# Sink attention with fp32 products: v and the scales kept in fp32, and three of a batch's four blocks projected between the pairs

## The chip, the core and the metric

The kernel runs on one core of one Trainium2 chip. The metric is the device time of one execution in microseconds: 1691.36 us, the median of three runs (1690.72 to 1691.65). The core has five engines with a queue each, in which instructions run in the order written: TensorE (PE, with its weight loads as PEld), VectorE (DVE), ScalarE (ACT), GpSimd (POOL) and SyncE (SP). They wait for each other by semaphores (`wait_ge`, `then_inc`).

## The reference

A half-step of a mixture-of-experts layer with sink attention (`ffn`), then a window and linear attention layer with an MLP, then the `ffn` half-step again with the same weights, on x of 4 batches, 512 tokens, 128 channels, all in fp32. The change lies in the sink attention, so it runs twice in an execution:

```python
h = _rmsnorm(x, attn_norm_w)
qkv = h @ qkv_w + qkv_b                      # 16 heads of q, 4 of k and of v, DH = 64
q = _apply_rope(q, sin, cos)
k = _apply_rope(k, sin, cos)
logits = jnp.einsum('bhqd,bhkd->bhqk', q, k) / math.sqrt(DH)
mask = (j > i) | (i - j > WINDOW)            # WINDOW = 128
logits = jnp.where(mask, -jnp.inf, logits)
lse = jax.nn.logsumexp(logits, axis=-1, keepdims=True)
denom_log = jnp.logaddexp(lse, attn_sink.reshape(1, H, 1, 1))
attn = jnp.exp(logits - denom_log)
y = jnp.einsum('bhqk,bhkd->bhqd', attn, v)
x = x + (y @ proj_w + proj_b)
```

## The kernel before

`sink_attention` runs over 4 batches (`b`), each of 4 blocks of 128 queries (`blk`), each of 8 pairs of heads. `n` counts a batch's 32 pairs, `m = n // 2` its 16 couples of pairs. A pair holds two heads of one key-value head. A block sees its own 128 keys and the 128 before (`keys(blk)` is 256, and 128 for block 0).

A batch has two stages. In **products** (L736) TensorE makes ten chunks of q and k, two fp32 products of 512 columns each (L733, L734), and the values (L752). VectorE, ScalarE and GpSimd rotate the chunks and split them into an fp16 high and low part. In **pairs** every engine has a loop over `n`:

- TensorE: `turn(n)` turns the pair's probabilities into `turned[n % 2]` (L796). On odd `n`, `score(m)` makes the scores two couples ahead: a mask product of 512 columns in each of two banks (L775), then six groups of two fp16 products (L780). `mix(n - 1)` multiplies the split probabilities with the split values, three fp16 products of 65 columns for each head and each 128 keys (L816). The 65th column is ones, so it gives the row's sum.
- VectorE: `row_max` (L503) reduces the scores of the next pair, `part_probs` (L510) makes the low part of the turned probabilities, `take` (L519) copies the mixed values out every second pair. At the end of a block stand `sink_terms` and `scales`.
- ScalarE: `exps` (L655, two heads), `round_probs` (L670), the fp16 high part, and the copies of y (L621).
- GpSimd: `scale_heads` (L597) multiplies a block's outputs with their scale, 1024 columns in one instruction.

The finished y of a block is turned by TensorE in two halves (`turn_y`, L719), copied to `yT` and projected (`project`, L726). For blocks 0 and 1 (`EARLY = 2`) this stands between the pairs of the block after. For blocks 2 and 3 it stands in the next batch's products, at the chunks in `TURNS` and `PROJECTS`. After the last batch nothing is left to lie beside it.

All orders are written out by hand; there is no planner. What couples the engines: `turn(n)` waits for the exponentials of `n` and for `part_probs(n - 2)`, `mix(n)` for `part_probs(n)`, `exps(n)` for `turn(n - 2)`, since `probs` has two buffers. The same kernel has another attention, `window_and_linear` (tiles `l_...`), whose pairs have three buffers of probabilities.

## Time and profile before

| | |
|---|---|
| median of three runs | 1691.36 us |
| the profiled execution | 1692.92 us |
| its span, first to last instruction | 1691.1 us |
| PE busy | 1208.6 us, 71% |
| DVE busy | 1114.1 us, 66% |
| ACT busy | 825.1 us, 49% |
| POOL busy | 692.8 us, 41% |
| mean granted TensorE clock | 0.862 |

Busy time counts an instruction from start to end. Two instructions of one engine overlap at their ends, and matmuls are pipelined, so the distance from one start to the next is what an instruction takes of its engine. The page's sum for an engine is a mean over stages with different limits. The sink attention fills about 30 to 383 us of the span and once more about 1030 to 1388 us.

### The profile page before, as it was taken

To read this page: it belongs to the slowest core of one execution; us is meant where nothing else is said; L and a number is where in the kernel's file an instruction comes from. 1 tells how busy PE (TensorE), PEld (TensorE's weight loads), DVE (VectorE), ACT (ScalarE), POOL (GpSimd) and SP (SyncE) were. 2 spreads that over 40 slices of the span, in tenths; PEclk is the share of its full clock that TensorE was granted. 3 is DMA by queue.
4 is the path that set the end of the run, shared out by engine and by line. 5 is a ranking of instruction groups with operands and counts; after the bars stand their busy time and mean duration, and the time that the engine had idled before them with its cause. 6 is when DMAs were issued, how large, how long until landed. Compare 5 with 4: busy or idle time off the path is not lost. (4 is left out here: it accounts for less than half of the span.)

```text
span 1691.1 us, 32304 instructions
## 1 busy us (share of the span) xinstructions
PE 1208.6 (71%) x10195; PEld 826.5 (49%) x10196; DVE 1114.1 (66%) x3286; ACT 825.1 (49%) x1993; POOL 692.8 (41%) x746
## 2 busy tenths in 40 slices
PE   3799999983478707878787675899999963688500
PEld 1465656662266503646464452566666652466300
DVE  4887878866745436777768645888888857555322
ACT  1565656662444305757576631656565652444200
POOL 0714141410277556464734002533333300577475
PEclk9899999995599957989898887899999985799855
DMA  3500000000043710010100000000000000244622
GB/s 104 190 2 2 2 1 2 2 2 25 18 98 100 77 33 22 17 26 14 26 14 14 2 0 0 1 2 2 1 2 2 2 1 25 52 99 96 59 53 65
DMA packets 59901, 53.00 MB, mean 31 GB/s; under 512 B 13426, under 2 KB 51956, under 8 KB 59764
## 3 DMA queue, kind: packets, MB, share of 16 engines
q0 software_dynamic: 10240, 20.99, 7.8%
q1 hardware_dynamic: 47588, 29.16, 5.9%
q8 instruction: 80, 1.31, 0.3%
q10 hardware_dynamic: 1936, 1.07, 0.2%
q14 instruction: 57, 0.47, 0.1%
HBM read 33.36 MB, written 15.73 MB: 29 GB/s over the span
## 5 line engine op out<-in xcount | busy, mean ns | idle before, releaser
L655 ACT ACTIVATE f_probs<-bank,f_neg_max 128x256 f32<-128x256 f32 (+1 forms) x512 | 200.8, 450 | 61.5 <-DVE f_neg_max L503 60.5
L597 POOL TENSOR_TENSOR f_y<-f_raw,f_scale 128x1024 f32<-128x1024 f32 x32 | 60.8, 1902 | 381.0 <-DVE f_scale L539 381.0
L1135 POOL DMA_INDIRECT f_tile_rows<-rows,f_tile_tokens x192 | 183.6, 956 | 51.6 <-issue 49.9
L510 DVE TENSOR_TENSOR f_p_low<-bank,f_p_high 128x512 f16<-128x512 f32 (+1 forms) x256 | 157.9, 617 | 34.2 <-ACT f_p_high L670 33.3
L503 DVE TENSOR_REDUCE f_neg_max<-bank 128x2 f32<-128x512 f32 (+1 forms) x256 | 156.7, 615 | 2.7 <-PE bank L780 2.7
L670 ACT ACTIVATE f_p_high<-bank 128x512 f16<-128x512 f32 (+1 forms) x256 | 140.8, 550 | 35.7 <-PE bank L796 33.1
L796 PE MATMUL bank<-const,f_probs 128*128 128x128 f32 x896 | 151.6, 287 | 4.5 <-ACT f_probs L655 3.3
L1219 DVE COPY f_tile_actT<-bank 128x128 f32<-128x128 f32 x192 | 56.0, 292 | 136.6 <-PE bank L1183 131.6
L816 PE MATMUL bank<-f_v_low,f_p_high 128*128 128x65 f16 x896 | 111.5, 197 | 44.7 <-DVE f_p_low L510 44.4
L1178 PE MATMUL bank<-w_up,f_tile_rowsT 128*128 x384 | 134.0, 432 | 0.1
L1203 ACT ACTIVATE f_tile_rowsT<-bank,col 128x128 f32<-128x128 f32 x192 | 70.6, 368 | 121.8 <-PE bank L1171 116.5
L1753 ACT ACTIVATE l_probs<-l_probs,l_neg_max 128x256 f32<-128x256 f32 (+1 forms) x256 | 108.2, 474 | 37.0 <-DVE l_neg_max L1526 36.7
L816 PEld LDWEIGHTS bank<-f_v_low,f_p_high 128*128 128x128 f16 x896 | 82.8, 98 | 84.1 <-DVE f_p_low L510 62.5
L816 PE MATMUL bank<-f_v_high,f_p_low 128*128 128x65 f16 x896 | 110.1, 196 | 0.0
L816 PE MATMUL bank<-f_v_high,f_p_high 128*128 128x65 f16 x896 | 109.0, 195 | 0.0
L1171 PE MATMUL bank<-const,f_tile_rows 128*128 128x128 f32 x192 | 60.7, 316 | 64.5 <-DMA f_tile_rows<-rows,f_tile_tokens 57.0
L796 PEld LDWEIGHTS bank<-const,f_probs 128*128 128x128 f32 x896 | 99.0, 144 | 9.9 <-ACT f_probs L655 9.0
L1526 DVE CUSTOM_DVE_ANT_0 l_probs<-bank,const_bf 128x256 f32<-128x256 f32 (+1 forms) x256 | 87.1, 386 | 23.9 <-PE bank L1881 23.3
L733 PE MATMUL bank<-f_hT,w_qk 128*128 128x512 f32 x160 | 88.3, 634 | 11.8 <-DVE f_rope_b L472 9.6
L470 DVE SCALAR_TENSOR_TENSOR f_rope_a<-bank,qk_bias,const 128x512 f32<-128x512 f32 x80 | 59.6, 744 | 49.9 <-PE bank L734 49.4
L1894 PE MATMUL bank<-const,l_probs 128*128 128x128 f32 x448 | 77.6, 292 | 18.2 <-ACT l_probs L1753 17.8
L581 POOL TENSOR_TENSOR f_k_low<-f_rope_a,f_k_high 128x512 f16<-128x512 f32 x16 | 18.5, 1157 | 173.8 <-ACT f_k_high L633 173.8
(294 smaller groups left out, 3354.5 us busy)
## 6 DMA issues: line engine op xcount, KB each, us to landing
expert_rows<-f_tile_y SPq DMA_DIRECT2D x192, 64.0 KB
w_up<-in_L_ffn_W_up SPq DMA_DIRECT2D x2, 2048.0 KB, 11.9
f_tile_rows<-rows,f_tile_tokens POOLq DMA_INDIRECT x192, 2.7
rows<-f_rms_rows SPq DMA_DIRECT2D x8, 256.0 KB, 2.6
l_own_a<-l_dup SPq DMA_DIRECT2D x16, 128.0 KB, 2.3
l_fetched_rows<-expert_rows,l_slots POOLq DMA_INDIRECT x64, 2.5
f_c_rows<-expert_rows,route_slot POOLq DMA_INDIRECT x64, 2.5
out_dram<-x SPq DMA_DIRECT2D x1, 1024.0 KB, 5.1
```

Source lines behind the costliest of these rows:

```text
L503: dve.tensor_reduce(at, scores[n % 4][:, 0:2 * w].rearrange("p (h k) -> p h k", h=2), AX.X, ALU.max, negate=True).then_inc(maxed, 1)
L510: dve.tensor_tensor(p_low[:, n % 2, 0:m // P, :], turned[n % 2][:, 0:m].rearrange("p (j q) -> p j q", q=P), p_high[:, n % 2, 0:m // P, :], ...
L655: last = act.activation(probs[:, n % 2, h, 0:w], scores[n % 4][:, h * w:(h + 1) * w], ACT.Exp, bias=neg[:, blk, col:col + 1])
L670: act.activation(p_high[:, n % 2, 0:m // P, :], turned[n % 2][:, 0:m].rearrange("p (j q) -> p j q", q=P), ACT.Copy).then_inc(p_rounded, 1)
L733: pe.matmul(ba[:, :], g.w_qk[:, ch, :], hT[:, :], start=True, stop=True)
L796: last = pe.transpose(turned[n % 2][:, at:at + P], probs[:, n % 2, h, j * P:(j + 1) * P], ident)
L816: last = pe.matmul(av[:, q * VW:(q + 1) * VW], p[:, n % 2, h * nk + j, :], vv[at], start=j == 0 and i == 0, stop=j == nk - 1 and i == 2)
L1135: pool.indirect_dma_start(out=rows[:, j, :], out_offset=None, in_=g.rows_dram, in_offset=bass.IndirectOffsetOnAxis(ap=idx[:, j:j + 1], axi ...
L1178: pe.matmul(b_up[(r8 - 1) % 2][:, 0:2 * DFF], rowsT[:, (r8 - 1) % 2, :], up, start=True, stop=True).then_inc(upped, 1)
L1526: last = dve.tensor_tensor_reduce(out=probs[:, n % 3, h, 0:w], in0=scores[n % 2][:, h * w:(h + 1) * w], in1=mask, scale=-1.0, scalar=3.0e3 ...
L1753: last = act.activation(probs[:, n % 3, h, 0:w], probs[:, n % 3, h, 0:w], ACT.Exp, scale=-1.0, bias=neg[:, blk, pr, h:h + 1])
L1894: last = pe.transpose(turned[n % 2][:, at:at + P], probs[:, n % 3, h, j * P:(j + 1) * P], c.ident)
```

## The change

- Masks and row maxima. The mask products (L775) go. `row_max` becomes two `tensor_tensor_reduce` a pair, which add the mask to the scores, write the negated result to `probs` and give the negated maximum. They wait for `turn(n - 2)`, as they now write `probs`.
- Exponentials. `exps` works in place on `probs` and sums its rows on the way (`accum_out`), so the column of ones goes.
- Probabilities and values stay fp32. `part_probs` and `round_probs` become one copy of a pair into `probsT`, which has four buffers. ScalarE copies pairs with `n % 4 == 1`, VectorE the others. The values are no longer split.
- `mix(m)` takes a couple of pairs at once. The values are the stationary operand (64 columns), the turned probabilities the moving one (128 columns), in fp32. The two heads of a group write partitions 0 to 63 and 64 to 127 of `av`, so y comes out already turned. It stands two couples after its turn instead of one pair after.
- Scales. GpSimd only spreads a block's scales over 64 columns (`spread_scales`), TensorE turns the spread scales (`turn_y`), and VectorE multiplies them with `raw` (`scale_y`) instead of ScalarE's copy. `take` moves to ScalarE and copies two couples at once.
- `EARLY = 3`: block 2's projection, too, stands between the pairs, and only block 3's in the next batch's products.

```diff
...
-        v_high = sb("v_high", [P, BPS, KVH, VW], F16)
-        v_low = sb("v_low", [P, BPS, KVH, VW], F16)
-        p_high = sb("p_high", [P, 2, 4, P], F16)
-        p_low = sb("p_low", [P, 2, 4, P], F16)
+        v = sb("v", [P, BPS, KVH, DH])
+        probsT = sb("probs_T", [P, 4, 4, P])
...
-        raw = sb("raw", [P, 2, HEADS, VW])
-        y = sb("y", [P, BPS, HEADS, DH])
+        sums = sb("sums", [P, 2, HEADS])
+        raw = sb("raw", [P, 2, QCH, P])
+        spread = sb("spread", [P, 2, HEADS, DH])
...
-        EARLY = 2
-        TURNS = {2: (4,), 3: (5,), 5: (6,), 6: (7,)}
-        PROJECTS = {4: 2, 8: 3}
+        EARLY = 3
+        TURNS = {3: (6,), 4: (7,)}
+        PROJECTS = {6: 3}
...
+                def scale_y(b, j):
+                    dve.wait_ge(y_turned, b * NH + j + 1)
+                    dve.wait_ge(taken, b * NH + j + 1)
+                    if j % 2 == 0 and j:
+                        dve.wait_ge(projected, b * BPS + j // 2)
+                    src = misc if j < 2 * EARLY else av
+                    dve.tensor_tensor(yT[:, 4 * (j % 2):4 * (j % 2) + 4, :], src[:, :].rearrange("p (j q) -> p j q", q=P),
+                                      raw[:, j // 2 % 2, 4 * (j % 2):4 * (j % 2) + 4, :], ALU.mult).then_inc(yT_ready, 1)
...
-                        at = neg[:, blk, 4 * k + half:4 * k + 4:2]
-                        dve.tensor_reduce(at, scores[n % 4][:, 0:2 * w].rearrange("p (h k) -> p h k", h=2),
-                                          AX.X, ALU.max, negate=True).then_inc(maxed, 1)
-                    def part_probs(n):
+                        mask = c.first[:, 0:w] if blk == 0 else c.band[:, 0:w]
+                        for h in range(2):
+                            col = 4 * k + half + 2 * h
+                            last = dve.tensor_tensor_reduce(out=probs[:, n % 2, h, 0:w], in0=scores[n % 4][:, h * w:(h + 1) * w], in1=mask,
+                                                            scale=-1.0, scalar=3.0e38, op0=ALU.add, op1=ALU.min,
+                                                            accum_out=neg[:, blk, col:col + 1])
+                        last.then_inc(maxed, 1)
+                    def copy_probs(n):
                         m = 2 * keys(n // PAIRS)
-                        dve.wait_ge(p_rounded, b * NP + n + 1)
-                        dve.tensor_tensor(p_low[:, n % 2, 0:m // P, :], turned[n % 2][:, 0:m].rearrange("p (j q) -> p j q", q=P),
-                                          p_high[:, n % 2, 0:m // P, :], ALU.subtract).then_inc(p_parted, 1)
-                    def take(m):
-                        blk, k = divmod(m, PAIRS // 2)
-                        dve.wait_ge(mixed, b * NP + 2 * m + 2)
-                        if k == 0 and blk >= 2:
-                            dve.wait_ge(y_ready, b * BPS + blk - 1)
-                        dve.tensor_copy(raw[:, blk % 2, 4 * k:4 * k + 4, :],
-                                        av[:, 0:4 * VW].rearrange("p (h e) -> p h e", e=VW)).then_inc(taken, 1)
+                        dve.wait_ge(p_turned, b * NP + n + 1)
+                        if n >= 4:
+                            dve.wait_ge(mixed, b * NM + n // 2 - 1)
+                        dve.tensor_copy(probsT[:, n % 4, 0:m // P, :],
+                                        turned[n % 2][:, 0:m].rearrange("p (j q) -> p j q", q=P)).then_inc(copied_v, 1)
...
-                        if n >= 3 and n % 2:
-                            take((n - 3) // 2)
-                        if 0 <= n - 1 < NP:
-                            part_probs(n - 1)
+                        if 0 <= n - 1 < NP and not by_scalar(n - 1):
+                            copy_probs(n - 1)
...
-                def scale_heads(b):
-                    for blk in range(BPS):
-                        pool.wait_ge(scaled, b * BPS + blk + 1)
-                        pool.tensor_tensor(y[:, blk, :, :], raw[:, blk % 2, :, 0:DH],
-                                           scale[:, blk % 2, :].unsqueeze(2).broadcast_to([P, HEADS, DH]), ALU.mult).then_inc(y_ready, 1)
+                def spread_scales(b):
+                    for blk in range(b * BPS, (b + 1) * BPS):
+                        pool.wait_ge(scaled, blk + 1)
+                        if blk >= 2:
+                            pool.wait_ge(y_turned, 2 * blk - 2)
+                        pool.tensor_copy(spread[:, blk % 2, :, :], scale[:, blk % 2, :].unsqueeze(2).broadcast_to([P, HEADS, DH])).then_inc(spread_out, 1)
...
-                            last = act.activation(probs[:, n % 2, h, 0:w], scores[n % 4][:, h * w:(h + 1) * w], ACT.Exp,
-                                                  bias=neg[:, blk, col:col + 1])
+                            last = act.activation(probs[:, n % 2, h, 0:w], probs[:, n % 2, h, 0:w], ACT.Exp, scale=-1.0,
+                                                  bias=neg[:, blk, col:col + 1], accum_out=sums[:, blk % 2, col:col + 1])
...
+                    def take(i):
+                        act.wait_ge(mixed, b * NM + 2 * i + 2)
+                        blk = b * BPS + i // 2
+                        if i % 2 == 0 and blk >= 2:
+                            act.wait_ge(yT_ready, 2 * blk - 2)
+                        act.activation(raw[:, blk % 2, 4 * (i % 2):4 * (i % 2) + 4, :], av[:, :].rearrange("p (j q) -> p j q", q=P),
+                                       ACT.Copy).then_inc(taken, 1)
+                    for n in range(NP + 3):
                         if n < NP:
                             exps(n)
-                        if 0 <= n - 1 < NP:
-                            round_probs(n - 1)
+                        if 0 <= n - 1 < NP and by_scalar(n - 1):
+                            copy_probs(n - 1)
+                        if n >= 7 and n < NP and n % 4 == 3 or n == NP + 2:
+                            take((n - 7) // 4 if n < NP else NH - 1)
...
-                        for bank in banks:
-                            pe.matmul(bank[:, 0:2 * w], ident_bf, mask, start=True, stop=False)
                         for h in range(2):
                             for i, (q, kk) in enumerate(((q_low, k_high), (q_high, k_low), (q_high, k_high))):
                                 for half, bank in enumerate(banks):
                                     rows = slice(half * DH, (half + 1) * DH)
                                     last = pe.matmul(bank[:, h * w:(h + 1) * w], q[rows, 2 * k + h, blk * P:(blk + 1) * P],
-                                                     kk[rows, k // 2, (blk + 1) * P - w:(blk + 1) * P], start=False, stop=h == 1 and i == 2)
+                                                     kk[rows, k // 2, (blk + 1) * P - w:(blk + 1) * P], start=i == 0, stop=i == 2)
...
+                            sem, count = taken_out(n - 2)
+                            pe.wait_ge(sem, b * per_batch(n - 2) + count)
...
+                    def mix(m):
+                        blk, k = divmod(m, PAIRS // 2)
+                        for n in (2 * m, 2 * m + 1):
+                            sem, count = taken_out(n)
+                            pe.wait_ge(sem, b * per_batch(n) + count)
+                        if m == 0:
+                            pe.wait_ge(v_added, b * 2 + 2)
+                        if m % 2 == 0 and m:
+                            pe.wait_ge(taken, b * NH + m // 2)
                         nk = keys(blk) // P
-                        kv = 2 * (k >= 2) + half
                         for h in range(2):
-                            q = 2 * h + half
+                            at = (2 * (k % 2) + h) * P
                             for j in range(nk):
-                                at = (slice(None), blk - nk + 1 + j, kv, slice(None))
-                                for i, (p, vv) in enumerate(((p_high, v_low), (p_low, v_high), (p_high, v_high))):
-                                    last = pe.matmul(av[:, q * VW:(q + 1) * VW], p[:, n % 2, h * nk + j, :], vv[at],
-                                                     start=j == 0 and i == 0, stop=j == nk - 1 and i == 2)
+                                for half in range(2):
+                                    rows = slice(half * DH, (half + 1) * DH)
+                                    last = pe.matmul(av[rows, at:at + P], v[:, blk - nk + 1 + j, 2 * (k >= 2) + half, :],
+                                                     probsT[:, (2 * m + half) % 4, h * nk + j, :], start=j == 0, stop=j == nk - 1)
...
-                        if n >= 1:
-                            mix(n - 1)
+                        if n >= 4 and n % 2 == 0:
+                            mix(n // 2 - 2)
+                        if n == NP + 1:
+                            mix(NM - 1)
...
-                        j = n % PAIRS - 4
+                        j = n % PAIRS - 3
                         if n > PAIRS and n < NP and n // PAIRS - 1 < EARLY:
-                            if j in (0, 1):
-                                turn_y(b, 2 * (n // PAIRS - 1) + j)
-                            if j == 2:
+                            if j in (0, 2):
+                                turn_y(b, 2 * (n // PAIRS - 1) + j // 2)
+                            if j == 4:
...
```

Three places of the order are shown, where the engines wait or are waited for. `bank` is PSUM, `f_probs` the probabilities, `f_p_high`, `f_p_low` and `f_v_high`, `f_v_low` the split operands, `f_probs_T` and `f_v` the new ones, `const_bf` the masks.

TensorE, in the middle of a block's pairs (blocks 1 to 3), from one turn to the second after it, before:

```order
L796 MATMUL bank<-const,f_probs 128x128 x4
L816 MATMUL bank<-f_v_low,f_p_high 128x65
L816 MATMUL bank<-f_v_high,f_p_low 128x65
L816 MATMUL bank<-f_v_high,f_p_high 128x65
...
L796 MATMUL bank<-const,f_probs 128x128 x4
L775 MATMUL bank<-const_bf 128x512 x2
L780 MATMUL bank<-f_k_high,f_q_low 128x256 x2
L780 MATMUL bank<-f_k_low,f_q_high 128x256 x2
L780 MATMUL bank<-f_k_high,f_q_high 128x256 x2
...
L816 MATMUL bank<-f_v_low,f_p_high 128x65
```

The same place now, at the first turn of scales of a block:

```order
L793 MATMUL bank<-const,f_probs 128x128 x4
L776 MATMUL bank<-f_k_high,f_q_low 128x256 x2
L776 MATMUL bank<-f_k_low,f_q_high 128x256 x2
L776 MATMUL bank<-f_k_high,f_q_high 128x256 x2
...
L718 MATMUL bank<-const,f_spread 128x128 x4
L793 MATMUL bank<-const,f_probs 128x128 x4
L812 MATMUL bank<-f_probs_T,f_v 64x128 x8
L793 MATMUL bank<-const,f_probs 128x128 x4
```

The mask products are gone, and the two groups of twelve products of 65 columns of a couple have become one of eight products of 128 columns, behind every second turn.

ScalarE in the pairs of one block, before:

```order
L655 ACTIVATE f_probs<-bank,f_neg_max 128x256 x2
L670 ACTIVATE f_p_high<-bank 128x512
L621 ACTIVATE f_yT<-bank 128x512
L655 ACTIVATE f_probs<-bank,f_neg_max 128x256 x2
L670 ACTIVATE f_p_high<-bank 128x512
L661 ACTIVATE f_sink_exps<-f_sink_args 128x32
```

ScalarE now:

```order
L649 ACTIVATE f_probs,f_sums<-f_probs,f_neg_max 128x256 x2
L671 ACTIVATE f_raw<-bank 128x512
L649 ACTIVATE f_probs,f_sums<-f_probs,f_neg_max 128x256 x6
L662 ACTIVATE f_probs_T<-bank 128x512
L649 ACTIVATE f_probs,f_sums<-f_probs,f_neg_max 128x256 x2
```

Of four pairs ScalarE now copies one and takes two couples once; the exponentials read and write `f_probs` and give `f_sums`.

VectorE in block 1's pairs, before:

```order
L503 TENSOR_REDUCE f_neg_max<-bank 128x2
L519 COPY f_raw<-bank 128x260
L510 TENSOR_TENSOR f_p_low<-bank,f_p_high 128x512
L503 TENSOR_REDUCE f_neg_max<-bank 128x2
L510 TENSOR_TENSOR f_p_low<-bank,f_p_high 128x512
```

VectorE now:

```order
L518 ISA f_probs,f_neg_max<-bank,const_bf 128x256
L518 ISA f_neg_max 128x1
L518 ISA f_probs,f_neg_max<-bank,const_bf 128x256
L518 ISA f_neg_max 128x1
L528 COPY f_probs_T<-bank 128x512
L465 TENSOR_TENSOR f_yT<-bank,f_raw 128x512
```

One reduction a pair has become two, each with a read of its accumulator; the copies out of `av` are gone, and the products with the scales have come in.

## Rows read from the trace of the kernel before

**Rows 1.** ScalarE's timeline, the sink exponentials at each block's end: start us, us, instruction
```profile
159.96 0.23 ACT L661 ACTIVATE f_sink_exps<-f_sink_args 128x32 f32<-128x32 f32 x1
...
174.90 0.22 ACT L661 ACTIVATE f_sink_exps<-f_sink_args 128x32 f32<-128x32 f32 x1
...
190.44 0.22 ACT L661 ACTIVATE f_sink_exps<-f_sink_args 128x32 f32<-128x32 f32 x1
...
203.54 0.23 ACT L661 ACTIVATE f_sink_exps<-f_sink_args 128x32 f32<-128x32 f32 x1 [0.36 <-DVE f_sink_args L529]
```

**Rows 2.** What PE waited for, 160 to 245.2 us: total us, times, longest
```profile
PE bank L816 <- DVE f_p_low L510: 4.9, 7, 2.0
PE bank L733 <- DVE f_rope_b L472: 1.0, 1, 1.0
```

**Rows 3.** TensorE's timeline, one couple of pairs in block 2
```profile
175.87 0.63 PE L796 MATMUL bank<-const,f_probs 128*128 128x128 f32 x4
...
176.71 0.63 PE L796 MATMUL bank<-const,f_probs 128*128 128x128 f32 x4
177.18 0.59 PE L775 MATMUL bank<-const_bf 128*128 128x512 bf16 x2
177.71 0.28 PE L780 MATMUL bank<-f_k_high,f_q_low 64*128 64x256 f16 x2
...
178.84 0.63 PE L796 MATMUL bank<-const,f_probs 128*128 128x128 f32 x4
```

**Rows 4.** TensorE's timeline a projection and what follows it
```profile
171.88 2.05 PE L726 MATMUL bank<-w_proj,f_yT 128*128 128x128 f32 x16
173.77 0.60 PE L796 MATMUL bank<-const,f_probs 128*128 128x128 f32 x4
```

**Rows 5.** All engines' timeline in the other attention, one pair
```profile
861.48 0.42 DVE L1526 CUSTOM_DVE_ANT_0 l_probs<-bank,const_bf 128x256 f32<-128x256 f32 x1
861.61 0.90 ACT L1753 ACTIVATE l_probs<-l_probs,l_neg_max 128x256 f32<-128x256 f32 x2
...
861.62 0.65 PE L1911 MATMUL bank<-l_probs_T,l_vv 128*32 128x128 f32 x16
861.83 0.08 DVE L1526 DVE_READ_ACCUMULATOR2_ANT l_neg_max<- 128x1 f32 x1
...
862.19 0.39 PE L1881 MATMUL bank<-l_own_a,l_dup 128*128 128x256 f16 x2
862.41 0.58 ACT L1763 ACTIVATE l_probs_T<-bank 128x512 f32<-128x512 f32 x1
```

**Rows 6.** ScalarE's timeline, squares with a sum of their row
```profile
1388.28 0.31 ACT L917 ACTIVATE f_square<-u 128x128 f32<-128x128 f32 x1
1388.49 0.19 ACT L917 ACTIVATION_READ_ACCUMULATOR f_square<-u 128x1 f32 x1
1388.71 0.31 ACT L917 ACTIVATE f_square<-u 128x128 f32<-128x128 f32 x1
```

**Rows 7.** VectorE's timeline in block 1, and one scaling on GpSimd
```profile
98.68 0.43 DVE L519 COPY f_raw<-bank 128x260 f32<-128x260 f32 x1
99.03 0.68 DVE L510 TENSOR_TENSOR f_p_low<-bank,f_p_high 128x512 f16<-128x512 f32 x1
99.63 0.68 DVE L503 TENSOR_REDUCE f_neg_max<-bank 128x2 f32<-128x512 f32 x1
...
279.52 1.90 POOL L597 TENSOR_TENSOR f_y<-f_raw,f_scale 128x1024 f32<-128x1024 f32 x1 [13.62 <-DVE f_scale L539]
```

**Rows 8.** TensorE's timeline after the last pair of the last batch
```profile
367.68 0.64 PE L796 MATMUL bank<-const,f_probs 128*128 128x128 f32 x4
...
380.67 2.05 PE L726 MATMUL bank<-w_proj,f_yT 128*128 128x128 f32 x16 [0.69 <-ACT f_yT L621]
```

**Rows 9.** Busy time and granted clock (the column after POOL) by stretch
```profile
190.50:203.50 13.00, 11.45 (x171) 8.55 (x166) 11.40 (x27) 9.82 (x24) 1.90 (x1) 1.00 0.00 1
231.50:245.20 13.70, 11.32 (x124) 7.56 (x118) 10.47 (x27) 8.84 (x29) 1.16 (x1) 0.75 0.01 2
```

133 lines of the change are left out of this document (51 added, 82 removed).

## The prediction

> **What bounds the kernel now.** I took the views in this order: the timeline of one engine to find a period, the waits of TensorE to see whether it is the one that ends last, the timeline of TensorE inside that period for the price of each step, and then the other attention of this kernel for the operations that the sink attention does not have yet.
>
> ScalarE's sink exponentials mark the ends of a batch's blocks [rows 1]. Block 1 takes 174.90 - 159.96 = 14.94 us, block 2 15.54, block 3 13.10. In the whole batch TensorE waits 4.9 us for the low parts of the probabilities and 1.0 us in the products [rows 2], so it is nearly always at work. One couple of pairs in block 2 goes from 175.87 to 178.84, 2.97 us [rows 3]: a turn is 177.18 - 176.71 = 0.47, a turn with a mix 0.84, so a mix is 0.37; the masks 0.53; the scores with a mix 1.13, so the scores alone 0.76. The sum 2 x 0.47 + 2 x 0.37 + 0.53 + 0.76 is 2.97, without a gap. A block has four couples and, if a finished block is projected beside it, two turns of y (0.47 each) and a projection of 1.89 [rows 4]: 4 x 2.97 + 2.83 = 14.7. Blocks 1 and 2 stand 0.2 and 0.8 above it. Block 3, with nothing beside it, has 11.9 us of TensorE in 13.10. VectorE is close behind: 0.60 for a reduction or a low part, 0.35 for a take [rows 7], hence 2.75 in a couple. So TensorE sets the pairs, and VectorE would be next.
>
> **TensorE, part by part.** The masks go, 0.53 a couple. The two mixes go, 0.74. The new mix of a couple is eight fp32 products of 128 columns with 64 stationary columns, which the sink attention has nowhere. Bounds from the nearest rows: a projection is eight fp32 products of 128 columns, one after the other, in 1.89, so 0.24 each [rows 4]. If the halves of partitions don't run side by side, the mix takes 1.9. The other attention has eight such products on quarters (32 columns each): from 861.62 the next product starts at 862.19, 0.57 us later [rows 5]. Quarters therefore run four at a time (2 x 0.24 = 0.48, and an end). Halves run at best two at a time; 0.57 is the lower end, as the moving columns are as many and fewer lie side by side. I take 4 x 0.24 = 0.95, which is the rate of rows 4 with the concurrency of rows 5. A couple becomes 2.97 - 0.53 - 0.74 + 0.95 = 2.65.
>
> The Trainium skill has a rule that speaks against this ("TensorE: Matmul & The Clock Gate", Part 3, The mechanism): weight loads overlap running matmuls only where the row groups differ. The column halves share all rows, so by it the loads would stand between the products, and the mix would come to the serial end. The quarters of rows 5 share all rows too and ran four at a time, so the trace disagrees with it.
>
> **ScalarE.** Two exponentials in place take 862.41 - 861.61 = 0.80 [rows 5]. Each now has a read of its accumulator behind it. The only such reads last 0.19; they begin 0.10 before the square ends, and the next square, which waits for the read, begins 0.22 after it [rows 6]. Nothing waits between our reads and the next exponential, so the same overlap leaves about 0.10 (0.19 - 0.10, rounded up). The ends are 0 (it hides wholly) and 0.22. A copy of 512 columns is 0.58 long [rows 5], or 0.49 with that overlap taken off. Of these a couple now has one, a copy or a take, instead of two. That is 4 x 0.50 + 0.49 = 2.5 a couple, 10.1 a block: below TensorE.
>
> **VectorE.** A reduction with the mask and its read go from 861.48 to 861.83, 0.35 [rows 5], two a pair 0.70. A copy of 512 columns out of PSUM has no row; the copy of 260 takes 0.35 and the difference of 512 takes 0.60 [rows 7]; I take 0.60, the ends are 0.35 and 0.70. A block has 8 x 0.70 + 6 x 0.60 + 2 x 0.60 for `scale_y` + about 1.2 for sinks, scales and adding = 11.6: below TensorE, not far.
>
> **The new ring.** A reduction now writes `probs` and waits for the turn two pairs before. Turn 0.63 [rows 3], two reductions and the last read 0.78, two exponentials with reads 1.1, back to the turn: 2.5 a couple against 2.65. It fits, with little to spare. Two places don't fit. After a block's end VectorE puts the scales (some 0.8) and the adding between two reductions: by following the queues from the last turn of the block, turn 3 of the next comes 0.7 late. And `take` on ScalarE waits for the mix of the turn before, behind which the next exponentials stand; beside a turn of y that costs 0.1. So 0.8 a block.
>
> **Sum of a batch.** Blocks 1 and 2: 4 x 2.65 + 2.83 + 0.8 = 14.2 each; block 3 has two turns beside it, and its projection comes after its mark: 10.6 + 0.9 + 0.8 = 12.3. Together 40.7 against 43.58: 2.9 less. Products between two batches: the turns of block 2 gone (-0.9), its projection stays in that stretch, the last two mixes 1.9 instead of 0.75 (+1.15), masks of the first scores (-0.6), the wait of 1.0 [rows 2] gone, since the second chunk now comes after the projection: -1.35. Block 0: masks of half size gone, four copies gone from VectorE, but two reductions and reads for one and the ring; I take -0.5, between -2 and +2. The splitting of the values was beside TensorE and saves nothing; GpSimd's spreading (1.90 for as many columns [rows 7]) ends before its turn.
>
> The end of each sink attention has nothing beside it. Before: from the last turn at 367.68 to the end of the last projection at 382.7, 15.0 us [rows 8], with two blocks to turn, copy and project. Now block 3 alone: a projection and two mixes to about 4.3; the copy, scales and spreading to about 4.7; then 0.6 + 0.7 + 0.6 + 0.7 for turning and scaling, and 2.0 to 3.8 for the projection: 9.3 to 11.1. I take 4.8 less.
>
> Altogether 8 x 2.9 + 6 x 1.35 + 8 x 0.5 + 2 x 4.8 = 23.2 + 8.1 + 4 + 9.6 = 45 us. The profiled execution took 1692.92, so 1648; the median of the runs stands 1.6 below it, which gives **1647 us**.
>
> **Rivals.**
>
> *ScalarE's reads cost 0.22.* For it: that is what rows 6 show from start to start. Against: a wait lies there. A block of ScalarE would be 16 x 0.12 = 1.9 longer, 12.0, the ring 2.75 a couple, and block 0 would be ScalarE's. Per batch some 0.4 x 3 for the ring, 0.2 x 3 at the takes, 2 in block 0: about 4, times 8 is 30: 1677 us. Chance 0.15.
>
> *The ring and the queues set the pairs.* For it: 2.5 and 2.65 are close, three engines at 75 to 90% in strict order rarely mesh, and block 2 stands 0.8 above its sum today. Then blocks 1 to 3 stay as long as now, and only products, half of the gain at block 0 and the ends remain: 8.1 + 2 + 9.6 = 20: 1672 us. Chance 0.14.
>
> *The halves don't run side by side*, the slower one. The place is the mix. At 1.9 it adds 0.95 in twelve couples and half of it in four, 13.3 a batch, 106 in all, of which some 10 fill waits: 1743 us. Each 0.1 of the mix is worth 1.4 x 8 = 11 us, so the change turns slower from a mix of 0.95 + 0.41 = 1.36 on. Against it stand the quarters in rows 5. Chance 0.07.
>
> *The clock falls.* In block 0 of a batch the granted clock is 0.75 over a stretch in which TensorE waits, in block 3 1.00 [rows 9]. With masks gone a greater share of TensorE's time is transposes and waiting. If the rest of block 0 and one of its neighbours ran at 1.2 GHz, their 15 us of TensorE would grow by up to 10 a batch, 80 in all: 1728 us. Against it: blocks 1 to 3 stay full. The Trainium skill says that transposes don't bring the full clock ("TensorE: Matmul & The Clock Gate", Part 4: PE-mode transpose); by it this rival would gain weight. Chance 0.04.
>
> **From this to the numbers.** The forecast, 0.60, has a range of its own from 1622 (mix 0.85, no stalls) to 1668 (mix 1.1). The range of 8 in 10 takes in the two milder rivals: 1622 to 1688. What lies within 0.2% (3.4 us) can't be told from no change by a measurement of this kernel. Faster: 0.60 and most of 0.29, 0.83 in all; within 0.2%: 0.04; slower: 0.07 + 0.04 and a rest of 0.02 from the milder ones, 0.13.
>
> **What the profile after would show.** The sink exponentials 14.2, 14.2 and 12.3 apart. The eight products of a couple in about 0.95, in bursts of two; one of 1.7 or more is the third rival. The read on ScalarE 0.10 from its start to the next exponential. No waits of the mix; the waits of TensorE at the turns, for the exponentials, about 0.8 a block; several in every couple would be the ring. The last projection ending 10 us after the last turn. The forecast is wrong if TensorE waits at most turns, or if a block is 15 us.

## The result

| | before | changed |
|---|---|---|
| median | 1691.04 us | 1680.53 us |
| lowest and highest of four | 1690.37, 1691.65 | 1679.91, 1684.06 |
| profiled execution, its span | 1692.92, 1691.1 | 1684.06, 1682.3 |
| mean granted TensorE clock | 0.862 | 0.853 |

The ratio is 0.9942, with a 95% interval of 0.993 to 0.9953. The change is faster, by 10.5 us instead of the forecast's 44: the direction was right, the size was not, and the time lies inside the wide range but outside the likeliest case's own.

The changed kernel's page gives PE 1199.6 us busy (71%), DVE 1082.1, ACT 791.4, POOL 662.0: each a little less than before, and none near the span. Below, the rows of the changed kernel that answer to those of before. First ScalarE's timeline, the sink exponentials at each block's end (start us, us, instruction), against [rows 1]:

```profile
159.45 0.22 ACT L655 ACTIVATE f_sink_exps<-f_sink_args 128x32 f32<-128x32 f32 x1
...
172.85 0.21 ACT L655 ACTIVATE f_sink_exps<-f_sink_args 128x32 f32<-128x32 f32 x1
...
188.17 0.22 ACT L655 ACTIVATE f_sink_exps<-f_sink_args 128x32 f32<-128x32 f32 x1
...
202.63 0.23 ACT L655 ACTIVATE f_sink_exps<-f_sink_args 128x32 f32<-128x32 f32 x1 [0.57 <-DVE f_sink_args L538]
```

From the first mark to the last there are 43.18 us, where before had 43.58 and the forecast 40.7. The three blocks are 13.40, 15.32 and 14.46 long, where the forecast had 14.2, 14.2 and 12.3. So almost nothing was won in the pairs. What TensorE waited for from 160 to 245.2 us (total us, times, longest), against [rows 2]:

```profile
PE bank L793 <- ACT f_probs L649: 7.4, 10, 2.4
PE bank L776 <- DVE f_rope_b L483: 1.1, 2, 0.8
```

The waits for the low parts are gone and waits at turns have come: 7.4 us in 10 places, none of them a wait of every couple. And one couple of TensorE in block 2, its timeline, against [rows 3]:

```profile
181.62 0.60 PE L793 MATMUL bank<-const,f_probs 128*128 128x128 f32 x4
182.16 1.09 PE L812 MATMUL bank<-f_probs_T,f_v 128*64 128x128 f32 x16
183.18 0.66 PE L793 MATMUL bank<-const,f_probs 128*128 128x128 f32 x4
183.77 0.28 PE L776 MATMUL bank<-f_k_high,f_q_low 64*128 64x256 f16 x2
...
184.53 0.33 PE L718 MATMUL bank<-const,f_spread 128*128 128x128 f32 x1
```

Read it by the starts: turn 0.54, mix 1.02, turn 0.59, scores 0.76. That is 2.91 without a gap between steps, where the forecast had 2.65 and before had 2.97. The mix does run two products at a time (one after another they would be 1.9), yet the turns around it cost 0.54 and 0.59 instead of 0.47.

**Where the time lies.** The table measures from the first turn of a block to the first turn of the next, in the second batch of the first half; the last two rows are for the whole trace.

| | before | changed | forecast of the difference |
|---|---|---|---|
| block 1 | 15.54 | 14.90 | -0.7 |
| block 2 | 15.52 | 15.31 | -1.3 |
| block 3 and the products up to the next batch | 40.49 | 40.68 | -0.8 - 1.35 |
| block 0, sum of differences over 8 batches | | +7.0 | -4 |
| from the last turn of each attention to the end of its last projection, both together | 30.21 | 21.43 | -9.6 |

In the first batch of each half, block 0 got longer (10.93 to 16.82 us) and block 1 shorter (21.39 to 14.90); for the sum of 7.0 the two are taken together, less the 0.65 that block 1 wins in every other batch. The first half's attention, first turn to last turn, took 0.8 us more than before, the second's 2.5 us more. So all that the change won, it won outside the attention's batches.

**The ends.** TensorE's timeline after the last pair of the second half's last batch, against [rows 8]:

```profile
1368.81 0.66 PE L793 MATMUL bank<-const,f_probs 128*128 128x128 f32 x4
...
1373.84 0.66 PE L718 MATMUL bank<-const,f_spread 128*128 128x128 f32 x4 [0.70 <-ACT f_raw L671]
1375.28 0.66 PE L718 MATMUL bank<-const,f_spread 128*128 128x128 f32 x4 [0.78 <-DVE f_yT L465]
1376.72 2.05 PE L725 MATMUL bank<-w_proj,f_yT 128*128 128x128 f32 x16 [0.78 <-DVE f_yT L465]
```

From the last turn to the end of the last projection: 1376.72 + 2.05 - 1368.81 = 9.96 us; in the same place before had 15.17, and the forecast was 9.3 to 11.1. In the first half the projection starts 7.92 us after the last turn, as here, but lasts 3.54 instead of 2.05, at the lower clock.

**Block 0.** Busy time and granted clock (the column after POOL) of the last batch's block 0 in the first half. Before:

```profile
317.10:326.10 9.00, 8.31 (x114) 5.29 (x115) 8.21 (x24) 7.81 (x26) 1.16 (x1) 1.00 0.01 2
```

The changed kernel, the whole block and a part of it:

```profile
314.60:326.10 11.50, 9.68 (x80) 5.55 (x80) 7.03 (x43) 8.50 (x37) 2.35 (x2) 0.70 0.00 1
317.70:324.40 6.70, 6.70 (x48) 3.90 (x48) 3.46 (x21) 3.90 (x17) 0.00 (x0) 0.50 0.00 1
```

The whole block is 2.5 us longer, and 6.7 us of it ran at 1.2 GHz, where before had 2.4 GHz throughout. Ahead of the fall TensorE had waited several times for the exponentials. Its timeline there:

```profile
314.60 0.44 PE L793 MATMUL bank<-const,f_probs 128*128 128x128 f32 x2 [0.82 <-ACT f_probs L649]
315.37 0.44 PE L793 MATMUL bank<-const,f_probs 128*128 128x128 f32 x2 [0.33 <-ACT f_probs L649]
...
316.66 0.44 PE L793 MATMUL bank<-const,f_probs 128*128 128x128 f32 x2 [0.41 <-ACT f_probs L649]
317.70 0.69 PE L793 MATMUL bank<-const,f_probs 128*128 128x128 f32 x2 [0.60 <-ACT f_probs L649]
...
321.76 0.42 PE L776 MATMUL bank<-f_k_high,f_q_high 64*128 64x256 f16 x2
321.98 0.42 PE L776 MATMUL bank<-f_k_high,f_q_low 64*128 64x256 f16 x2
...
325.02 0.27 PE L776 MATMUL bank<-f_k_high,f_q_high 64*128 64x256 f16 x2
325.13 0.27 PE L776 MATMUL bank<-f_k_high,f_q_low 64*128 64x256 f16 x2
```

The same products start 0.22 us apart in the slow stretch and 0.11 behind it. Added up over the eight batches from the windows view, before spends 55.5 us at the lower clock and the changed kernel 83.7.

### The profile page after: what moved, and what is told of

The parts are those of the page before. It is cut to its first block and busy times, and to the rows that moved or that the text cites. A ratio compares the mean times of both kernels' runs of the same rounds, so it can differ in the third digit from the quotient of the medians.

```text
span 1682.3 us, 31009 instructions
## 1 busy us (share of the span) xinstructions
PE 1199.6 (71%) x9041; PEld 818.8 (49%) x9044; DVE 1082.1 (64%) x3914; ACT 791.4 (47%) x2297; POOL 662.0 (39%) x746
## 5 line engine op out<-in xcount | busy, mean ns | idle before, releaser
L649 ACT ACTIVATE f_probs<-f_probs,f_neg_max 128x256 f32<-128x256 f32 (+1 forms) x512 | 241.2, 472 | 103.3 <-DVE f_neg_max L518 101.2
L518 DVE CUSTOM_DVE_ANT_0 f_probs<-bank,const_bf 128x256 f32<-128x256 f32 (+1 forms) x512 | 176.1, 386 | 78.6 <-PE bank L793 78.1
L793 PE MATMUL bank<-const,f_probs 128*128 128x128 f32 x896 | 160.3, 298 | 59.9 <-ACT f_probs L649 58.6
L613 POOL COPY f_spread<-f_scale 128x1024 f32<-128x1024 f32 x32 | 33.3, 1040 | 396.9 <-DVE f_scale L550 396.9
L528 DVE COPY f_probs_T<-bank 128x512 f32<-128x512 f32 (+1 forms) x192 | 119.2, 621 | 20.2 <-PE bank L812 17.0
L812 PE MATMUL bank<-f_probs_T,f_v 128*64 128x128 f32 x1792 | 128.5, 285 | 0.0
L812 PEld LDWEIGHTS bank<-f_probs_T,f_v 128*64 128x64 f32 x1792 | 98.1, 140 | 21.5 <-issue 12.8
L649 ACT ACTIVATION_READ_ACCUMULATOR f_probs<-f_probs,f_neg_max 128x1 f32 x512 | 95.9, 187 | 0.0
L594 POOL TENSOR_TENSOR f_k_low<-f_rope_a,f_k_high 128x512 f16<-128x512 f32 x16 | 18.5, 1155 | 186.9 <-ACT f_k_high L632 186.9
L632 ACT ACTIVATE f_q_high<-f_rope_a 128x512 f16<-128x512 f32 x64 | 40.2, 628 | 102.4 <-POOL f_rope_a L602 87.5
L733 PE MATMUL bank<-f_hT,w_rot 128*128 128x512 f32 x160 | 83.3, 602 | 0.0
```

Source lines behind the costliest of these rows:

```text
L518: last = dve.tensor_tensor_reduce(out=probs[:, n % 2, h, 0:w], in0=scores[n % 4][:, h * w:(h + 1) * w], in1=mask, scale=-1.0, scalar=3.0e3 ...
L528: dve.tensor_copy(probsT[:, n % 4, 0:m // P, :], turned[n % 2][:, 0:m].rearrange("p (j q) -> p j q", q=P)).then_inc(copied_v, 1)
L649: last = act.activation(probs[:, n % 2, h, 0:w], probs[:, n % 2, h, 0:w], ACT.Exp, scale=-1.0, bias=neg[:, blk, col:col + 1], accum_out=su ...
L733: pe.matmul(bb[:, :], g.w_rot[:, ch, :], hT[:, :], start=True, stop=True).then_inc(qk_made, 1)
L793: last = pe.transpose(turned[n % 2][:, at:at + P], probs[:, n % 2, h, j * P:(j + 1) * P], ident)
L812: last = pe.matmul(av[rows, at:at + P], v[:, blk - nk + 1 + j, 2 * (k >= 2) + half, :], probsT[:, (2 * m + half) % 4, h * nk + j, :], star ...
```

## The experiments

Beside these kernels the kernel before took 1688.83 to 1691.18 us by the median; the ratios are against it, with their 95% intervals. Two theories stood at the start. *Shapes*: TensorE's own couple sets blocks 1 to 3, and each change between products on the full array, on 64 columns and on 64 rows costs about 0.1 us. *Ring*: two buffers of probabilities tie the engines together, and their round sets the pairs.

**Three buffers.** `probs` gets a third buffer, and a reduction waits for the turn three pairs before it:

```
-        probs = sb("probs", [P, 2, 2, 2 * P])
+        probs = sb("probs", [P, 3, 2, 2 * P])
-                        if n >= 2:
-                            dve.wait_ge(p_turned, b * NP + n - 1)
+                        if n >= 3:
+                            dve.wait_ge(p_turned, b * NP + n - 2)
```

> The changed kernel with three buffers of probabilities instead of two, so a reduction with the mask waits for the turn three pairs before. Theory 1 (shapes): what the forecast missed is TensorE's own time, about 0.1 us wherever neighbouring products cover the array differently (full width, 64 columns, 64 rows), 0.26 us a couple of pairs; the ring hardly matters: 1674 to 1681 us against 1680.5 of the changed kernel, and the 0.7 us wait at a block's third turn goes at best. Theory 2 (ring): the two buffers couple TensorE, VectorE and ScalarE, and the waits of TensorE at its turns (59.9 us in all) are what ate the gain: 1650 to 1665 us.

Measured: 1675.00 us, ratio 0.9917 (0.99 to 0.9933). Block 1 takes 14.77 us, block 2 still 15.31. So the round of two buffers does not set blocks 1 to 3. The gain lies mostly in block 0, 12.90 against 13.91 us in the second batch.

**Mix on the full array.** Four products of 128 stationary columns instead of eight of 64. Both heads of a couple then use the even pair's probabilities, so the output is another one.

```
-                                for half in range(2):
-                                    rows = slice(half * DH, (half + 1) * DH)
-                                    last = pe.matmul(av[rows, at:at + P], v[:, blk - nk + 1 + j, 2 * (k >= 2) + half, :],
-                                                     probsT[:, (2 * m + half) % 4, h * nk + j, :], ...)
+                                kv = 2 * (k >= 2)
+                                last = pe.matmul(av[:, at:at + P], v[:, blk - nk + 1 + j, kv:kv + 2, :]...,
+                                                 probsT[:, 2 * m % 4, h * nk + j, :], ...)
```

> The changed kernel with four mix products of 128 stationary columns (both key-value heads side by side) instead of eight of 64: as many columns go through the array in as much time, but no product uses a half of the array's columns. It leaves out the odd pair's probabilities, both heads take the even pair's. Theory 1 (shapes): a couple's mix with the turn before it falls from 0.54 + 1.02 to about 0.47 + 0.87 us, and where TensorE is the limit (blocks 1 to 3, twelve couples in each of eight batches) the time falls by 12 to 20 us, to 1661 to 1668. Theory 2 (ring): the freed time becomes waits at the turns, 1676 to 1681.

Measured: 1662.41 us, ratio 0.984 (0.9824 to 0.9857). TensorE's timeline in block 2 of this kernel:

```profile
185.16 0.60 PE L793 MATMUL bank<-const,f_probs 128*128 128x128 f32 x4
185.59 1.06 PE L811 MATMUL bank<-f_probs_T,f_v 128*128 128x128 f32 x8
186.49 0.60 PE L793 MATMUL bank<-const,f_probs 128*128 128x128 f32 x4
187.02 0.28 PE L776 MATMUL bank<-f_k_high,f_q_low 64*128 64x256 f16 x2
```

Turn 0.43, mix 0.90, turn 0.53: 0.29 less than the same three steps of the changed kernel, with the same number of columns streamed. So the halves of the array cost 0.11 ahead of the mix, 0.12 in it and right behind it, and 0.06 in the turn that follows. Twelve such couples in eight batches would be 28 us; 18 by the medians came. In the traces block 1 gets 0.56 us shorter, block 2 0.70 and block 3 with the products 0.60, about half of 4 x 0.29, since TensorE now waits more at the turns (9.5 us in 13 places from 160 to 245 us); the rest came in block 0. *Shapes* gave the right range and the price of TensorE's own steps, and with that price gone the ring takes back half of it in blocks 1 to 3.

**Turn, turn, scores, mix.** The mix goes behind the scores, which makes three changes of shape out of four:

```
-                        if n >= 4 and n % 2 == 0:
-                            mix(n // 2 - 2)
-                        if n == NP + 1:
+                        if n >= 3 and n % 2 and n < NP:
+                            mix((n - 3) // 2)
+                        if n == NP:
                             mix(NM - 1)
```

> The changed kernel with the mix of a couple moved from behind its second turn after next to behind the scores: TensorE runs turn, turn, scores, mix, with three changes of shape a couple instead of four. Theory 1 (shapes): one change fewer is 0.1 us in 128 couples, up to 13 us, of which block 0 gives nothing: 1669 to 1675 us. Theory 2 (ring): two turns close together leave VectorE and ScalarE less time to make the second's probabilities, the waits grow: 1680 to 1695 us.

Measured: 1705.26 us, ratio 1.0093 (1.0076 to 1.011), which is above both expectations. With two buffers two turns side by side need both pairs of exponentials at once. TensorE's timeline in block 2:

```profile
181.77 0.66 PE L793 MATMUL bank<-const,f_probs 128*128 128x128 f32 x4
184.01 0.66 PE L793 MATMUL bank<-const,f_probs 128*128 128x128 f32 x4 [1.58 <-ACT f_probs L649]
```

**The same order with three buffers.**

> The changed kernel with three buffers of probabilities, and with each couple of pairs in the order turn, turn, scores, mix. Theory 'shapes' (TensorE's own couple sets the pairs, a change of tile shape costs about 0.1 us): without waits such a couple is 0.97 + 0.76 + 1.03 = 2.76 us against 2.90, so 8 x 14 x 0.14 = 16 us less than the 1675.0 of three buffers alone: 1657 to 1664 us. Rival 'queues' (two turns side by side need two pairs of exponentials at once, and a third buffer doesn't help): the waits of up to 1.6 us at the second turn of a couple stay, 1680 to 1705 us.

Measured: 1684.29 us, ratio 0.9972 (0.9962 to 0.9983). The third buffer takes 21 us off this order, and still the second turn of a couple waits (0.78 us at 180.36, 0.38 at 187.44), 8.0 us in 12 places from 161 to 246 us. A couple without waits is 183.22 to 185.97 = 2.75 us, as *shapes* had it. The rival was right that this gain is lost in waits at the second turn, and wrong that the third buffer doesn't help.

**Two blocks projected early**, as before, in the changed kernel (`EARLY`, `TURNS` and `PROJECTS` as they were).

> The changed kernel with the old places of the projections: blocks 0 and 1 between the pairs, 2 and 3 in the next batch's products (EARLY = 2). By the traces the end of each sink attention, from the last turn on, is 5.3 to 5.7 us shorter than before, and all else together 3 us longer. If that shorter end comes from block 2's projection being early, this kernel loses it: 1688 to 1692 us. If it comes from the shorter chain of one block (no part of it through GpSimd's scaling after the last copy), 1680 to 1685.

Measured: 1690.83 us, ratio 1.0008 (0.9998 to 1.0018). From the last turn's last product to the last one of the last projection there are 14.4 us at both ends; with three blocks early it was 10.8 and 9.3, and 14.4 and 14.5 before. Blocks 1 and 2 are the same to 0.01. Without the early third block the whole rest of the change is worth nothing.

**No row sums.** The exponentials write no sums, and the denominators are made of something else, so the output is another one.

```
-                                                  bias=neg[:, blk, col:col + 1], accum_out=sums[:, blk % 2, col:col + 1])
+                                                  bias=neg[:, blk, col:col + 1])
```

> The changed kernel whose exponentials leave out the row sums (the denominators are made of something else), so that no accumulator is read on ScalarE. Theory 'TensorE and its clock': blocks 1 to 3 stay as long as they are, and only block 0 may gain from a shorter way to its turns, 1674 to 1680 us. Rival 'reads' (the 16 reads a block of 0.09 us lengthen the way from the reduction to the turn, and that way sets the pairs): 0.09 x 2 for each pair of block 0 and half of it elsewhere, 8 x (1.4 + 2.2) = 29 less, about 1650 us.

Measured: 1667.19 us, ratio 0.9874 (0.9852 to 0.9896), between the two. Blocks 1 and 2 get 0.19 us shorter each, once for the stall at their start and not for each read; block 3 with the products 0.56; block 0 0.7 on average. The read itself, in ScalarE's timeline of the changed kernel:

```profile
176.47 0.19 ACT L649 ACTIVATION_READ_ACCUMULATOR f_probs<-f_probs,f_neg_max 128x1 f32 x1
176.56 0.49 ACT L649 ACTIVATE f_probs<-f_probs,f_neg_max 128x256 f32<-128x256 f32 x1
```

It holds the next instruction back by 0.09, as forecast, not by 0.22. All of them together still cost 13 us by the medians.

**The kernel before without its mask products.** The causal mask is left out.

```
-                        for bank in banks:
-                            pe.matmul(bank[:, 0:2 * w], ident_bf, mask, start=True, stop=False)
```

> The kernel before, without its mask products, so that the causal mask is left out. Theory 'masks 0.41' (a mask product fills a gap that the change of tile shape would leave anyway): a couple of TensorE falls from 2.97 to 2.56, and VectorE's 2.75 takes over, so 0.22 x 12 x 8 = 21 us less and a little in block 0: 1664 to 1670 us. Rival 'TensorE alone' (0.53 a couple is won in full): 0.53 x 12 x 8 = 51 us less, 1636 to 1645 us.

Measured: 1675.30 us, ratio 0.9913 (0.989 to 0.9936): 5 us above the first theory's range and 30 above the other's. A turn is 174.05 to 174.61 = 0.56 now, as there is a change of shape behind it, so the masks were worth 1.00 - 0.56 = 0.44 of a couple (0.47 + 0.53 before). TensorE waits 6.8 us for the low parts in 157 to 241 us, and block 2 goes from 15.52 to 14.71: 0.20 a couple, which makes 2.77, close to the 2.75 worked out for VectorE.

**A filler in block 0.** Ahead of each turn of block 0 stands one product of 512 fp16 columns, into the bank that the turn writes next; it runs while TensorE would wait.

```
+                        if blk == 0:
+                            pe.matmul(turned[n % 2][:, :], k_high[:, 0, 0:P], k_high[:, 0, :], start=True, stop=True)
+                            pe.wait_ge(probed, b * NP + n + 1)
```

> The changed kernel with one product of 512 fp16 columns ahead of each turn of a batch's block 0, into the bank that the turn writes afterwards; it runs while TensorE would wait for the exponentials. Theory 'clock': TensorE's waits in block 0 are followed by 7 to 10 us at the lower clock (0.50), in which its work takes twice as long; kept busy it stays at 1.00, block 0 of a batch gets 2 to 3 us shorter, 1657 to 1667 us. Rival 'ring' (the way through reduction, exponentials and turn sets block 0 and the clock follows from it without a price): 8 products of up to 0.2 us are added in each of 8 blocks, 1680 to 1692 us.

Measured: 1677.43 us (1671.67 to 1680.61), ratio 0.9938 (0.9915 to 0.9961): by the medians no clear gain over the changed kernel, and outside both expectations, above the theory's and below the rival's. But the profiled execution, the fastest with 1671.67, shows the mechanism. The last batch's block 0 of its first half:

```profile
312.60:321.90 9.30, 8.33 (x88) 4.86 (x88) 6.92 (x43) 8.48 (x37) 2.37 (x2) 1.00 0.01 3
```

The clock stays at 1.00 and the block takes 9.3 us instead of 11.5. In its other batches some of the lower clock remains, 39.7 us in all. One wait is left that a single filler can't cover, the fourth turn of a batch (n = 3), behind the normalization of the next batch's rows in VectorE's queue. The filler kernel's timelines, TensorE's and VectorE's:

```profile
150.71 0.44 PE L798 MATMUL bank<-const,f_probs 128*128 128x128 f32 x2 [2.40 <-ACT f_probs L649]
```
```profile
146.94 1.67 DVE L435 TENSOR_TENSOR f_hn<-x,st_mean 128x512 f32<-128x512 f32 x1
148.63 0.69 DVE L438 TENSOR_TENSOR f_hn<-f_hn,st_rr 128x512 f32<-128x512 f32 x1
```

**Filler and third buffer.**

> The changed kernel with three buffers of probabilities and the filler product of 512 fp16 columns ahead of each turn of block 0. Theory 'clock and ring each have their part of block 0': the filler took the time at the lower clock from 83.7 to 39.7 us, at about 0.3 us for each us of it, and the third buffer was worth 5 us; both together 1660 to 1668 us. Rival 'one and the same' (the third buffer and the filler win the same waits): 1671 to 1677 us.

Measured: 1668.49 us, ratio 0.9874 (0.9852 to 0.9896). That lies between the two, 0.5 us above the theory's upper edge and 2.5 below the rival's lower one, so by the time alone this is open; 6.5 us less than with three buffers alone, and the lower clock down to 36.0 us.

**More fillers**: eight at the fourth turn and three between the first two scores.

> As the kernel with the third buffer and the filler, with eight filler products instead of one at the fourth turn of a batch (where TensorE waits 2.4 us, while VectorE normalizes the next batch's rows) and three between the first two scores. Theory 'clock': the stretches at the lower clock that are left in block 0 go too, except in the first batch of each half; up to 20 us less of it at 0.3 each, 3 to 6 us below the kernel with one filler: 1656 to 1664 us. Rival 'the clock doesn't follow from these waits': the same time at the lower clock, and the fillers in the way, 0 to 10 us above it.

Measured: 1669.10 us, ratio 0.9884 (0.9863 to 0.9906). The lower clock is down to 18.8 us, nearly all of it in the first batch of a half. The profiled execution's block 0 takes 11.53 us in each of the four middle batches, where the kernel with one filler had 11.53 to 13.00. The median did not follow: 0.6 us more, so the second half of the theory missed, and the rival's time came. In the two profiles the attentions, first turn to last turn, are 4.6 us shorter with more fillers, while all that lies outside them takes 4.2 us longer. The granted clock of the changed kernel alone ran from 0.853 to 0.858 over its four executions, so one profile doesn't speak for the median.

**The filler in the kernel before.**

> The kernel before with the filler product of 512 fp16 columns ahead of each turn of block 0. Theory 'the change pays in the clock': before has 55.5 us at the lower clock in the eight batches against 83.7, so it wins less by the filler than the changed kernel (3.1 us by the medians, 12 by the profiled executions): 1680 to 1690 us. Rival 'the filler serves both alike': 10 us or more less, below 1680 us.

Measured: 1689.16 us, ratio 0.9994 (0.9983 to 1.0006): nothing won, inside the theory's range near its upper edge. Its profile has 30.4 us at the lower clock, where before had 55.5. So less time at the lower clock doesn't shorten every kernel.

**Scales first.** In VectorE's order the scales and the adding of a block stand behind a copy, and the copy waits for a turn. VectorE's timeline in the kernel with filler and third buffer:

```profile
189.41 0.69 DVE L528 COPY f_probs_T<-bank 128x512 f32<-128x512 f32 x1 [1.77 <-PE bank L817]
190.02 0.17 DVE L545 TENSOR_TENSOR f_den<-f_sums,f_sink_exps 128x16 f32<-128x16 f32 x1
...
191.01 0.41 DVE L518 CUSTOM_DVE_ANT_0 f_probs<-bank,const_bf 128x256 f32<-128x256 f32 x1
```

Nothing that the scales need comes from that turn, and the reductions for the block's fourth turn stand 1.0 us late behind them. The edit puts them ahead:

```
+                        if n > PAIRS and n % PAIRS == 1:
+                            scales(n // PAIRS - 1)
+                        if n > 2 * PAIRS and n % PAIRS == 1 and n // PAIRS - 2 < EARLY:
+                            add_proj(b, n // PAIRS - 2)
                         if 0 <= n - 1 < NP and not by_scalar(n - 1):
                             copy_probs(n - 1)
```

> The kernel with three buffers and one filler product, with the scales and the adding of a block placed ahead of the copy of turned probabilities in VectorE's order, in which they now stand behind it. Theory 'order on VectorE' (the stall at the third turn of a block, 0.70 us in block 2, comes because the copy waits 1.77 us for its turn and the scales start only behind it; the third buffer can't help as long as this order stands): the stall goes, 0.4 to 0.7 us in blocks 1 to 3, 8 x 1.2 to 1.8 = 10 to 14 less than 1668.5: 1654 to 1660 us, blocks 1 and 2 at 14.3 and 14.6. Rival 'TensorE has it anyway' (the projection ahead of these turns and the spreading behind the scales take the stall's place): 1666 to 1671 us, block 2 stays at 15.3.

Measured: **1655.31 us**, ratio 0.9784 (0.9768 to 0.98), the fastest of all. Its marks on ScalarE:

```profile
157.80 0.22 ACT L655 ACTIVATE f_sink_exps<-f_sink_args 128x32 f32<-128x32 f32 x1
...
198.75 0.23 ACT L655 ACTIVATE f_sink_exps<-f_sink_args 128x32 f32<-128x32 f32 x1 [0.57 <-DVE f_sink_args L538]
```

40.95 us from the first to the last, against 43.18. Block 1 is 14.22 and block 2 14.54, and TensorE has no wait left in block 2: three couples of 2.90 and one of 2.96, and 2.88 for the two turns of y and the projection, make 14.54. VectorE runs the scales inside its wait:

```profile
187.30 0.17 DVE L550 TENSOR_TENSOR f_scale<-f_den,f_sink_exps 128x16 f32<-128x16 f32 x1
187.39 0.28 DVE L448 TENSOR_TENSOR u<-bank,u 128x128 f32<-128x128 f32 x1
188.45 0.69 DVE L528 COPY f_probs_T<-bank 128x512 f32<-128x512 f32 x1 [0.77 <-PE bank L817]
```

**Scales first with two buffers, and with three but no filler.**

> The changed kernel, with its two buffers and no filler, and only the scales and the adding ahead of the copy in VectorE's order. Theory 'both are needed' (with two buffers the reduction ahead of the scales already waits for the turn that the copy waits for, so scales and copy stand behind the same turn in either order): nothing is won, blocks 1 and 2 stay at 14.9 and 15.3, 1677 to 1682 us. Rival 'the order alone' (the third buffer had no part in it): 10 to 13 us less, 1666 to 1670 us.

> As before this one, with the third buffer, still without the filler. Theory 'both are needed': the third buffer gave 5 us and the order behind it 13, so 1675.0 - 13 = 1662, 1659 to 1666 us; the filler's part is then the difference to 1655.3, 5 to 8 us. Rival 'the filler made the gain' (with the clock at the lower level in block 0 the order wins little): 1668 to 1675 us.

Measured: 1672.82 us, ratio 0.9912 (0.9895 to 0.993), and 1661.48 us, ratio 0.984 (0.9824 to 0.9857). With two buffers the order alone wins 5 to 8 us, by the ratios and by the medians (block 2 is 15.01), between the two expectations, so "both are needed" was too strong, and the order alone is not the whole: with two buffers the scales cover only the short wait between the reduction and the copy, which is 0.22 us in block 2 of the changed kernel. Order and third buffer together give 17 to 19 us on the changed kernel, more than the order (5 to 8) and the buffer (4 to 6) apart, and the filler on top of them 6 or more.

## Why the prediction was right in sign and wrong in size

- **The price of TensorE's couple: this step failed, and it carries most of the miss.** The prediction summed 2 x 0.47 + 0.95 + 0.76 = 2.65. The trace shows 0.54 + 1.02 + 0.59 + 0.76 = 2.91. The concurrency was right, 1.02 and not 1.9. What was missing is the cost at each change of shape. [Rows 3] could have warned of it: there the turn behind a mix and ahead of the full-array mask is 0.47, and nothing in it changes shape; removing the masks put a full-array turn directly ahead of products on 64 rows, and the new mix put products on 64 columns between two turns. The mix on the full array took 0.29 off these same steps. Twelve couples by 0.26 are 3.1 us a batch, 25 in all. That is where the time lies, not what taking it away would win: the mix on the full array kept about half. Of the 0.26, 0.12 is the second turn, now ahead of products on 64 rows; it is the same 0.1 by which the term for the masks (-0.53) was too large, as the kernel before without them showed (0.44). One of the prediction's own signs of being wrong, a block of 15 us, is there: block 2 takes 15.31. The 14.2 for block 1 also counted four full mixes, where its first two are block 0's and take 0.64 instead of 1.02.
- **Block 0: failed in sign.** -0.5 a batch was taken, within -2 and +2; about +0.9 came. The ring made TensorE wait there (the clock-free part: a third buffer won 4 to 6 us, by the ratios and by the medians), and behind these waits the clock fell for longer than before, 28 us more at 1.2 GHz. The last batch of the first half prices it: from first turn to first turn 11.57 us, with 6.7 of them at the lower clock, and 9.25 with the filler and none; 2.3 for 6.7, a third. Of the 28 us that makes some 9, an estimate from that one block; part of it lies in the first batches, where other waits hide it. How far it carries is open: in the kernel before, 25 us less at the lower clock won nothing, though the fillers that brought it take time of their own.
- **Stalls of 0.8 a block: right in block 2**, by the same queue that was named. TensorE waits 0.70 at the block's fourth turn (at 179.78; it is turn 3 in the prediction's count from 0), and block 2 is 4 x 2.91 + 2.83 + 0.84. In block 1 the stalls came to about 1.1. The prediction took the stall as given; it was the cheapest thing to remove.
- **Products, -1.35 a batch: not reached.** With block 3 they grew by 0.2 where 2.2 less was forecast; about 1.0 of that is the four dearer couples, and the stretch from the last turn of a batch to the first of the next won 0.84.
- **The ends, -4.8 each: right in their range.** 5.2 less in the second half by the end of the projection, 3.6 in the first, where the clock fell in it; the new ends are 9.97 us, inside the 9.3 to 11.1, and 11.46, above it.
- **ScalarE's read at 0.10: right in size**, and its rival at 0.22 is out. But the sum put nothing at it, since the ring with the reads came out below TensorE's couple, and without the reads the kernel was 13 us faster, mostly by 0.7 us in block 0 and 0.56 in block 3 with the products. **The halves side by side: right.** Here the Trainium skill says that weight loads overlap running matmuls only where the row groups differ ("TensorE: Matmul & The Clock Gate", Part 3, The mechanism). The mix took 1.02 us for eight products of 0.24, so the trace of the changed kernel disagrees once more.
- **The rivals.** *The ring sets the pairs* gave 1672 us and came closer in time than the forecast, for another reason: a third buffer took at most 0.13 us off blocks 1 to 3, and TensorE's couples there have no gap. *The clock falls* had 0.04 and 1728 us: it does fall in block 0, at a price of some us rather than 80. Its neighbours stayed full, transposes or not: this stretch of block 1 in the fastest kernel, with 36 of them (28 of probabilities, 8 of scales) and its mixes, stands at 1.00:

```profile
157.00:168.50 11.50, 10.70 (x126) 7.87 (x122) 10.20 (x42) 9.67 (x36) 1.04 (x1) 1.00 0.00 0
```

The batches' -35 became +3.3, the ends gave 8.8 of 9.6, and 3.3 us came from elsewhere: 0.5 ahead of the first turn, 2.8 in the routing and the experts. That middle part took 675 to 682 us from kernel to kernel, though the edits hardly touch it; what moves it is open.

## What to carry to other kernels

Price a new order of matmuls with its neighbours: the distance from start to start holds only for the shape that followed in that trace, so add a term for each place where the tile's rows or columns change, and look in the rows for a place that shows it. When a stall is forecast from a queue's order, ask at once whether what stands ahead in that queue must be there: here four lines moved, with one more buffer, won more than the whole change. And where an engine's waits get more numerous, look at its clock in that stretch before explaining the difference by the waits alone.

## What was not expected of the hardware

- Between two TensorE steps of one shape next to nothing is lost: the turn ahead of the mask products took 0.47 us, for four products 0.11 apart. Between full-array products and products on 64 rows or 64 columns about 0.1 us is lost, each time. In the changed kernel the last product of a turn starts 0.20 us ahead of the first score, where products of a turn lie 0.11 apart.
- At the lower clock, which came behind waits of 0.3 to 0.8 us at nearly every turn, the same 256-column products stood 0.22 us apart instead of 0.11. A filler product in those waits kept the clock at 1.00 in that block, and the block took 9.3 us instead of 11.5. By medians the filler was worth 6 us in the two kernels with a third buffer, and nothing that can be told in the changed kernel and the one before.
- VectorE's first step of the normalization (L435, 512 columns) took 0.69 us in the two places of the changed kernel's trace where GpSimd did nothing beside it, and 1.41 to 1.67 us in the six where GpSimd's L594 ran at its start. It stands ahead of the fourth turn of a batch, which waits 2.4 us in the filler kernel. No run moves one of the two, so the cause is not shown.
